# A recommendation tower on one core: picked ids converted to f32 by ScalarE in every iteration, compared with constants on VectorE

**Profiler page.** The page is one execution under the profiler, slowest core; times in us unless marked ns, Lnnn a source line. Parts: engine busy times, 40 slices in busy tenths (PEclk is TensorE's granted clock), DMA queues, the critical chain, the costliest instruction groups (busy, mean ns, idle before and its releaser), DMA issues.

```text
span 386.2 us, 14243 instructions
## 1 busy us (share of the span) xinstructions
PE 335.7 (87%) x6036; PEld 304.4 (79%) x6036; DVE 215.0 (56%) x716; ACT 133.5 (35%) x261; POOL 262.8 (68%) x280
## 2 busy tenths in 40 slices
PE   0477764999779998899999999999999999998966
PEld 0466744999679985899879987999799978997755
DVE  4358971788117951579247952887177926831010
ACT  2255430344314342233433352344234433332512
POOL 5778777776777747777577777777777777776000
PEclk9989996999969998999999999999999999999999
DMA  7994256232423242231423233232423233222000
GB/s 195 258 264 127 55 153 202 69 93 60 136 60 110 53 125 61 56 109 48 137 54 101 57 70 131 52 110 67 131 54 110 54 111 89 54 51 71 2 3 0
DMA packets 19163, 36.15 MB, mean 94 GB/s; under 512 B 8562, under 2 KB 11130, under 8 KB 19134
## 3 DMA queue, kind: packets, MB, share of 16 engines
q0 software_dynamic: 8704, 17.84, 18.3%
q1 hardware_dynamic: 10430, 17.88, 15.3%
HBM read 35.69 MB, written 0.01 MB: 92 GB/s over the span
## 4 chain that ended last, share of the span: by engine, by line
PE 84%; issue 7%; DMA 2%; ACT 2%; POOL 2%; DVE 2%; POOLq 0%
PE group_ps L371 35%; PE mlp_ps L418 15%; PE gram_ps L396 15%; PE group_ps L382 8%; PE mlp_ps L427 7%; PE mlp_ps L435 2%; PE mlp_ps L406 2%; DMA emb<-tbl,idx 2%; POOL emb L342 2%; DVE onehot L626 1%; ACT embT L489 1%; DVE table_lo L636 1%; ACT zT L544 1%; DMA idx<-ids 0%; ACT table_hi L489 0%
## 5 line engine op out<-in xcount | busy, mean ns | idle before, releaser
L342 POOL DMA_INDIRECT emb<-tbl,idx x272 | 262.0, 963 | 92.0 <-issue 81.1
L629 DVE TENSOR_SCALAR onehot<-pids,table_row 125x256 fp32r<-125x256 int32 x504 | 156.4, 385 | 34.0 <-PE group_ps L371 34.0
L489 ACT ACTIVATE embT<-group_ps 128x256 f32<-128x256 f32 (+3 forms) x160 | 88.6, 581 | 142.9 <-PE group_ps L371 94.5
L371 PE MATMUL group_ps<-onehot,table_hi 125*128 125x256 f32 x576 | 86.6, 294 | 22.1 <-DVE table_lo L636 15.4
L371 PEld LDWEIGHTS group_ps<-onehot,table_hi 125*128 125x128 f32 x576 | 76.1, 196 | 23.1 <-issue 17.5
L371 PE MATMUL group_ps<-onehot,table_lo 125*128 125x256 f32 x576 | 82.9, 288 | 0.0
L371 PEld LDWEIGHTS group_ps<-onehot,table_lo 125*128 125x128 f32 x576 | 76.4, 197 | 0.0
L396 PE MATMUL gram_ps<-embT 128*32 128x27 f32 x4096 | 58.4, 198 | 20.5 <-issue 16.1
L652 DVE STREAM_TRANSPOSE grams<-gram_ps 128x864 f32<-128x864 f32 x16 | 17.3, 1083 | 103.3 <-PE gram_ps L396 103.3
L396 PEld LDWEIGHTS gram_ps<-embT 128*32 128x32 f32 x4096 | 48.6, 111 | 32.0 <-issue 28.3
L418 PE MATMUL mlp_ps<-zT,w_sb 128*128 128x256 f32 (+1 forms) x288 | 61.5, 364 | 0.6 <-ACT zT L489 0.6
(11 more groups left out here) (30 smaller groups left out, 52.8 us busy)
## 6 DMA issues: line engine op xcount, KB each, us to landing
pids<-picked_ids SPq DMA_DIRECT2D x8, 640.0 KB
emb<-tbl,idx POOLq DMA_INDIRECT x272, 2.5
pids<-picked_ids SPq DMA_DIRECT2D x8, 512.0 KB, 3.9
stage<-tbl SPq DMA_DIRECT2D x3, 448.0 KB
w_sb<-tbl SPq DMA_DIRECT2D x3, 448.0 KB
feat<-dense_x SPq DMA_DIRECT2D x8, 128.0 KB, 2.0
zT<-dense_x SPq DMA_DIRECT2D x8, 128.0 KB
w_sb<-w_pairs SPq DMA_DIRECT2D x1, 512.0 KB
```

The source lines that it names most:

```text
L342: nc.gpsimd.indirect_dma_start(out=emb[t][:, n, :], out_offset=None, in_=tables[f], in_offset=bass.IndirectOffsetOnAxis(ap=idx[t][:, f:f + ...
L371: mm = pe.matmul(group_ps[n % 2][:, 0:NB], part[0:ROWS, k, c, :], onehot[k % OH_BUFS][0:ROWS, c, :], start=(r == 0 and c == 0), stop=(r == ...
L489: return nc.scalar.activation(o, x, ACT.Copy)
L629: last = nc.vector.tensor_scalar(onehot[k % OH_BUFS][0:ROWS, c, :], pids[0:ROWS, k, :], table_row[0:ROWS, c:c + 1], None, ALU.is_equal)
```

**Starting point.**

- median of 3 runs: 389.85 us (385.77 to 391.06)
- profiled execution, its own time: 388.34 us
- its span: 386.2 us
- TensorE matmul busy: 335.7 us, 87%
- TensorE weight load busy: 304.4 us, 79%
- VectorE busy: 215.0 us, 56%
- ScalarE busy: 133.5 us, 35%
- GpSimd busy: 262.8 us, 68%
- chain that ended last: PE 84%, issue 7%, DMA, ACT, POOL and DVE 2% each

**Reference program.**

```python
e = jnp.stack([tbl_0[ids[:, 0]], tbl_1[ids[:, 1]],
...
               tbl_25[ids[:, 25]]], axis=1)          # (2048, 26, 128)
combined = jnp.concatenate([e, dense_x[:, None, :]], axis=1)
interact = jnp.einsum('bfd,bgd->bfg', combined, combined)
z = interact[:, _TRIU_I, _TRIU_J]                    # 351 pairs, k=1
h = jnp.concatenate([z, dense_x], axis=1)
h = jnp.maximum(h @ W_top1 + b_top1, 0.0)            # 479 -> 512
h = jnp.maximum(h @ W_top2 + b_top2, 0.0)            # 512 -> 256
y = h @ W_top3                                       # 256 -> 1
```

**Modification.** ScalarE's conversion of the ids (int32 to f32 in place, minus 8p) is done in every iteration. It stands in the orders as `("ids", 0)` for the first four tables of the next iteration and `("ids", 1)` for the last five of the present one. VectorE waits for the conversion instead of the load and compares f32 with the constant c throughout. The column `table_row`, its iota and its copy are removed.

```diff
--- before.py
+++ after.py
@@ -68,22 +68,22 @@
     ("split", 0), ("pick", 0), ("turn", 0, 0), ("split", 1), ("split", 2), ("onehot", 3), ("turn", 0, 1), ("pick", 1),
     ("split", 3), ("pick", 2), ("split", 4), ("onehot", 4), ("pick", 3), ("split", 5), ("onehot", 5), ("pick", 4),
     ("split", 6), ("split", 7), ("onehot", 6), ("pick", 5), ("onehot", 7), ("turn", 0, 2), ("turn", 0, 3),
-    ("dense", 0), ("onehot", 8), ("split", 8), ("pick", 6), ("onehot", 0), ("turn", 0, 4), ("turn", 1, 0),
+    ("dense", 0), ("onehot", 8), ("split", 8), ("pick", 6), ("ids", 0), ("onehot", 0), ("turn", 0, 4), ("turn", 1, 0),
     ("pick", 7), ("onehot", 1), ("pick", 8), ("turn", 1, 1), ("turn", 1, 2), ("onehot", 2), ("turn", 1, 3),
     ("gram", 0, 0), ("turn", 1, 4), ("gram", 0, 1), ("turn", 1, 5), ("square", 0), ("gram", 1, 0), ("gram", 1, 1),
     ("pairs", 0),
 ]
 ORDER = [
-    ("square", 1), ("turn", 0, 0), ("onehot", 3), ("pick", 0), ("pairs", 1), ("pick", 1), ("layer", 0),
+    ("square", 1), ("turn", 0, 0), ("onehot", 3), ("pick", 0), ("pairs", 1), ("ids", 1), ("pick", 1), ("layer", 0),
     ("turn", 0, 1), ("onehot", 4), ("pick", 2), ("onehot", 5), ("layer", 1), ("turn", 0, 2), ("pick", 3), ("pick", 4),
     ("onehot", 6), ("pick", 5), ("pick", 6), ("onehot", 7), ("pick", 7), ("layer", 2), ("layer", 3), ("onehot", 8),
-    ("turn", 0, 3), ("onehot", 0), ("dense", 0), ("pick", 8), ("turn", 0, 4), ("layer", 4), ("onehot", 1),
+    ("ids", 0), ("turn", 0, 3), ("onehot", 0), ("dense", 0), ("pick", 8), ("turn", 0, 4), ("layer", 4), ("onehot", 1),
     ("turn", 1, 0), ("turn", 1, 1), ("layer", 5), ("turn", 1, 2), ("turn", 1, 3), ("onehot", 2), ("gram", 0, 0),
     ("gram", 0, 1), ("turn", 1, 4), ("turn", 1, 5), ("square", 0), ("layer", 6), ("gram", 1, 0), ("gram", 1, 1),
     ("pairs", 0),
 ]
 LAST = [
-    ("turn", 0, 0), ("pick", 0), ("square", 1), ("pairs", 1), ("pick", 1), ("onehot", 3), ("turn", 0, 1),
+    ("turn", 0, 0), ("pick", 0), ("square", 1), ("pairs", 1), ("ids", 1), ("pick", 1), ("onehot", 3), ("turn", 0, 1),
     ("onehot", 4), ("layer", 0), ("pick", 2), ("onehot", 5), ("pick", 3), ("pick", 4), ("layer", 1), ("onehot", 6),
     ("turn", 0, 2), ("onehot", 7), ("layer", 2), ("turn", 0, 3), ("pick", 5), ("pick", 6), ("pick", 7),
     ("turn", 0, 4), ("layer", 3), ("pick", 8), ("dense", 0), ("onehot", 8), ("turn", 1, 0), ("layer", 4),
@@ -166,8 +166,6 @@
         table_lo = sb("table_lo", [P, NP_, CHUNKS, D], F32R)
         pids = sb("pids", [P, NP_, NB], I32)
         onehot = [sb(f"onehot{k}", [P, CHUNKS, NB], F32R) for k in range(OH_BUFS)]
-        row_int = sb("row_int", [P, CHUNKS], I32)
-        table_row = sb("table_row", [P, CHUNKS])
         row0_int = sb("row0_int", [P, 1], I32)
         row0 = sb("row0", [P, 1])
         pidf = pids.bitcast(F32)
@@ -203,7 +201,6 @@
         s_ident0 = sem("s_ident0")
         s_ident = sem("s_ident")
         s_rows = sem("s_rows")
-        s_table_row = sem("s_table_row")
         s_row0 = sem("s_row0")
         s_pidf = [sem(f"s_pidf{h}") for h in range(2)]
         s_staged = [sem(f"s_staged{k}") for k in range(NP_)]
@@ -321,7 +318,6 @@
 
         @block.gpsimd
         def _(pool):
-            nc.gpsimd.iota(row_int[:], pattern=[[1, CHUNKS]], base=0, channel_multiplier=CHUNKS).then_inc(s_rows, 1)
             nc.gpsimd.iota(row0_int[:], pattern=[[0, 1]], base=0, channel_multiplier=-CHUNKS).then_inc(s_rows, 1)
             nc.gpsimd.memset(ident[:], 0.0).then_inc(s_ident0, 1)
             pool.wait_ge(s_ident0, 1)
@@ -488,9 +484,9 @@
             def copy(o, x):
                 return nc.scalar.activation(o, x, ACT.Copy)
 
-            def first_ids(h):
-
-                act.wait_ge(s_pids[h], 16)
+            def float_ids(i, h):
+
+                act.wait_ge(s_pids[h], i * 16 + 16)
                 part = slice(HALVES[h][0], HALVES[h][-1] + 1)
                 nc.scalar.activation(pidf[:, part, :], pids[:, part, :], ACT.Identity,
                                      bias=row0[:, 0:1]).then_inc(s_pidf[h], 1)
@@ -561,6 +557,8 @@
                 for kind, *what in order:
                     if kind == "split":
                         split_table(*what)
+                    elif kind == "ids":
+                        float_ids(i + 1 if what == [0] else i, *what)
                     elif kind == "pick":
                         take_picked(i, order, prev, *what)
                     elif kind == "turn":
@@ -574,12 +572,11 @@
                     elif kind == "pairs":
                         pairs_out(i if what == [0] else before, *what)
 
-            act.wait_ge(s_rows, 2)
+            act.wait_ge(s_rows, 1)
             copy(row0[:], row0_int[:]).then_inc(s_row0, 1)
-            copy(table_row[:], row_int[:]).then_inc(s_table_row, 1)
             act.wait_ge(s_row0, 1)
             for h in range(2):
-                first_ids(h)
+                float_ids(0, h)
             iteration(0, FIRST, None, None)
             act.wait_ge(s_weights, 16 * WEIGHT_LOADS)
             iteration(1, ORDER, FIRST, 0)
@@ -612,22 +609,15 @@
 
                 for h, part in enumerate(HALVES):
                     if k == part[0]:
-                        if first_batch(i):
-                            dve.wait_ge(s_pidf[h], 1)
-                        else:
-                            dve.wait_ge(s_pids[h], i * 16 + 16)
+                        dve.wait_ge(s_pidf[h], i + 1)
                 if order:
 
                     before = (k - OH_BUFS) % NP_
                     n = group(order, "pick", before) - (NGROUPS if k < OH_BUFS else 0)
                     dve.wait_ge(s_group, i * NGROUPS + (n + 1))
                 for c in range(CHUNKS):
-                    if first_batch(i):
-                        last = nc.vector.tensor_scalar(onehot[k % OH_BUFS][0:ROWS, c, :], pidf[0:ROWS, k, :],
-                                                       float(c), None, ALU.is_equal)
-                    else:
-                        last = nc.vector.tensor_scalar(onehot[k % OH_BUFS][0:ROWS, c, :], pids[0:ROWS, k, :],
-                                                       table_row[0:ROWS, c:c + 1], None, ALU.is_equal)
+                    last = nc.vector.tensor_scalar(onehot[k % OH_BUFS][0:ROWS, c, :], pidf[0:ROWS, k, :],
+                                                   float(c), None, ALU.is_equal)
                 last.then_inc(s_onehot, 1)
 
             def low_table(k):
@@ -640,7 +630,6 @@
                     dve.wait_ge(s_lo, NP_)
                     nc.vector.memset(w1_sb[64:P, KC - 2, :], 0.0).then_inc(s_zero, 1)
 
-            dve.wait_ge(s_table_row, 1)
             for k in range(OH_BUFS):
                 one_hot(0, k)
```

**Forecast.** TensorE was taken to bound the kernel where the change acts. VectorE's gain and the second-half conversion counted nothing; six holds of 0.34 us, 2.0 us, on 389.85 us gave a stated 391.5 us, range 387 to 395.5.

**After the run.** Change in run time: +1.5%.

| | before | changed |
|---|---|---|
| median, first comparison | 389.10 us (4 runs, 385.77 to 391.06) | 394.39 us (4 runs, 390.47 to 397.38) |
| ratio, 95% interval | | 1.0152 (1.0087 to 1.0217) |
| span of the profiled execution | 386.2 us | 391.9 us |
| VectorE busy | 215.0 us | 174.6 us |
| ScalarE busy | 133.5 us | 148.1 us |

The kernel lost about 1.5%. VectorE's busy time fell by 40 us, ScalarE's rose by 15, and GpSimd's, which the diff does not touch but for one iota, rose by 9. In two later comparisons on other occasions the same changed kernel stood at 1.0127 and 1.0184. Ratios are taken from the faster executions of each kernel alone, medians and ranges from all of them, so a ratio need not be the quotient of two medians.

The account below looks back on a forecast made before the run.

Parts of the forecast that it names:

- The limit: TensorE bounds from 50 to 357 us; waits ending its idle time almost only instruction issue, 14.3 us; VectorE does not appear.
- The conversion takes 1.15 and 1.36 us, 17.6 us in all: On ScalarE, fourteen more conversions: seven of 1.15 us and seven of 1.36 us, 17.6 us in all.
- The hold of turn (0, 4): First-half conversion before turn (0, 3)'s copy overruns a 0.81 us margin by 0.34 us, iterations 1 to 6: 2.0 us.
- The second half costs nothing: Conversion between the pair copy and pick 1's copy fits ScalarE's idle time, ids landed long before; nothing expected.
- The strongest way to slower: Delay reaches dense and pick 8 copies; ScalarE stops TensorE 0.8 us twice per iteration, 11 us, near 401; slower 0.07.
- VectorE's gain lies off the path, so I count it as nothing.: On VectorE, 504 compares at 280 instead of 342 ns free about 31 us; TensorE does not wait for it.

**Why the prediction was right in its range and too low in its sum.**

The main cause of the measured 1.5% is that two parts of the change meet: ScalarE's conversion of the first half of the ids delays one transpose of TensorE, that of turn (0, 4), in iterations 1 to 6 (the hold below), by 1.7 us in all, and VectorE compares with a constant, which also lengthens GpSimd's gathers. Taking either away takes most of the loss away. With the conversion moved behind pick 7 the kernel was at 1.0038 of the time before, with an f32 column in place of the constants at 1.0018, with both at 1.0008; with both parts present it was at 1.0152, 1.0127 and 1.0184 in three comparisons. That the pair costs this much is measured; that the longer gathers are what carries the second part is not shown.

The forecast time was 391.5 us, and 394.39 were measured, inside the range of 387 to 395.5. That is in part luck: against the kernel before in the same comparison, 389.10 us, the loss was 5.3 us, and the one term of the forecast's sum, 2.0 us for the held transpose, covers less than half of it. The terms also add up to 391.9 us and not to 391.5 (389.85 + 2.0).

- **The limit: TensorE bounds the steady part.** Right. Between 190 and 340 us the changed kernel's trace has one wait of TensorE of 0.2 us for issue beside the short holds. VectorE's compares became shorter and nothing came of it.
- **The conversion takes 1.15 and 1.36 us, 17.6 us in all.** Right in size: medians and bounds came out the same, and ScalarE's busy time rose by 14.6 us, less than 17.6 since neighbouring instructions overlap a little (the sum of their durations rose by 17.5).
- **The hold of turn (0, 4): a margin of 0.81 us, a conversion of 1.15, so 0.34 us six times, 2.0 us.** Right in place and nearly in size. Successive instructions of ScalarE overlap by 0.11 us here, so the copy of turn (0, 3) came 1.04 us later and not 1.15, and the transpose began 0.05 us behind the copy: 1.04 + 0.05 - 0.81 is 0.28 us. The start moved from 0.96 us behind the last matmuls of pick 8 to 1.32 us in iteration 1 and 1.22 to 1.23 in iterations 2 to 6, 1.7 us in all, and not in iterations 0 and 7. With the conversions in the same places but int32 compares, hence without longer gathers, the kernel stood at 1.0041, 1.6 us. A second conversion in the same place moved the start by another 1.04 us in each of six iterations and the kernel by about 6 us in all, so a hold here does reach the end.
- **The second half costs nothing.** Right: in the changed trace the conversion ends at 165.00 us and the copy of pick 1 begins at 165.02, as pick 1 ends on TensorE. The kernel with the conversions in place, the first of them moved earlier and column compares stood at 1.0008.
- **The strongest way to slower, 0.8 us twice per iteration on further banks.** It did not occur: the transposes behind turn (0, 4) kept their distances.
- **"VectorE's gain lies off the path, so I count it as nothing."** This is the step that failed. The gain is nothing, but the new form of the compare was priced only by what it does for VectorE, and it has a price beside the hold: with the same hold the kernel stood at 1.0018 with an f32 column and at 1.0041 with int32 compares, and at 1.0127 to 1.0184 with constants, 3 to 6 us more. Without the hold the constants cost nothing clear of noise, 1.0007 and 1.0038. What the traces show of the constant form is longer gathers beside it: 84 of 272 between 0.97 and 1.2 us in place of 22, the last 136 gathers in 172.5 us in place of 169.05. GpSimd had no slack to absorb that: from 186 us on it left 0.3 us between two gathers, in the trace before as well. TensorE, which never waited for a gather after 50 us in the trace before, then did once: 1.3 us with the conversion moved away from the held place, 1.5 us with constants and no conversions, 0.5 us in one of three traces of the changed kernel itself. These waits are too short and too rare to make the 3 to 6 us.

The Trainium skill, page "SBUF — State Buffer", section "Who interferes with whom", says that VectorE in a two-port mode contends with GpSimd for a shared pair of ports, that tensor_scalar can enter such a mode, and that an instruction with one SBUF input outside these modes does not contend. The traces agree in direction: the form that went from one compare to the next in 0.23 us came with long gathers, the one that took 0.32 us did not. Which mode ran is not recorded in the traces, and a long gather was longer by 0.09 us, less than half of one compare's 0.28 us.

**What stays open.** The hold of 1.7 us does not make up the measured 4.9 to 7.2 us, and the rest depends on both parts being there, but the traces do not locate it. In the profiled executions the stretch from turn (0, 4) of iteration 3 to that of iteration 6 took 123.2 us before, 124.4 to 124.5 with the hold and column compares, and 123.8 to 124.4 with the hold and constants: there the constants added nothing. The sixteen executions of the changed kernel ran from 388.89 to 398.79 us, and the profiled ones, at 394.00, 388.89 and 391.83, are none of the longest.

The first profile was 5.8 us longer than that of the kernel before. Of this, 2.6 us lie behind turn (0, 4) of the last iteration, 43.4 us in place of 40.8, at a mean granted clock of 0.92 in place of 0.96, since TensorE ran more of that part at 1.2 GHz. The clock there did not go with the edits: the kernel with an f32 column had the same 0.92 and 42.5 us and stood at 1.0018, and four traces, one of them of the changed kernel, had 0.99 to 1.00 and 39.0 to 39.7 us. So these 2.6 us are no evidence of a cost of the change. The other 3.2 us contain the 1.7 us of hold. The issue gaps in front of the Gram matmuls rose from 16.1 to 18.3 us, but such gaps are no evidence either: the kernel with the conversion moved and the column has more of them at 1.0008. Its waits of TensorE (total, times, longest):

```profile
PE gram_ps L396 <- issue: 19.2, 12, 3.6
```

Over whole executions the mean granted clock of the profiled ones was 0.956 to 0.973 in all kernels, without order. After 50 us single gathers of 2.1 to 4.9 us stand in six of the ten traces, three of them of the changed kernel (4.1 to 4.2 us each, at 96 to 141 us), and not in that of the kernel before; whether one falls later in the long executions was not seen.

**What to carry to other kernels.**

Where an in-order engine copies out double-buffered banks, price new work on it by the margin at the place where it is put: the distance from the end of the copy to the first instruction that reuses its bank. 1.15 us in an idle gap of 2.8 us cost nothing measurable, and the same work a few steps later in ScalarE's order held TensorE six times. A change to VectorE's instruction form should also be priced for GpSimd beside it, by the spread of GpSimd's own durations and by how close GpSimd is to its own limit. Two small costs on different engines need not add: test them in a square, one, the other, both and neither. And profile a long execution as well as a short one where the executions of one kernel scatter by more than the effect.

**What the runs showed of the hardware that was not expected.**

- A compare of 125x256 f32 ids with a constant follows the one before in 0.23 us on average within a burst, and with a column of one value per partition in 0.32 us, whether the ids are int32 (5.11 us for 16) or f32 (7.60 us for 24). The source type made no difference of note.
- Indirect gathers issued by GpSimd, the last 136 of a trace: beside compares with a constant 39 to 44 of some 65 took 0.97 to 1.08 us, beside compares with a column 3 to 5 of some 80; the median of all is 0.944 to 0.947 us in every kernel. Over the whole trace 16 to 22 of 272 were over 0.97 us with columns, 81 to 91 with constants.
- From turn (0, 4) of the last iteration to the end, the same work took 39.0 to 39.7 us at a mean granted clock of 0.99 to 1.00 (four traces), 40.8 to 42.0 us at 0.96 (three) and 42.5 to 43.4 us at 0.92 (three), and this did not go with the edit. It is as large as the effects under test here.
